# A radix-four cosine transform in a spectral layer, with its scaling moved to ScalarE and its loads put in another order

## The chip, the cores and the metric

One NeuronCore of a Trainium2 chip runs the whole program; the other cores are idle. The metric is the device time of one launch in microseconds (us), as the median of three runs. The engines are called PE (TensorE), DVE (VectorE), ACT (ScalarE), POOL (GpSimd) and SP (SyncE, which here only issues DMAs).

## The reference

The input is four images of 56 by 56 tokens with 128 channels. Two layers follow each other; each has a mixing step and a step on tokens, each behind a layer norm and with a residual. The change touches the token step of layer 0, a spectral filter:

```
Vf   = rfft(phi, n=8192, axis=0)                      # 16 filters
Uf_p = rfft(u, n=8192, axis=1)
Uf_m = rfft(u * sgn, n=8192, axis=1)                  # sgn = +1, -1, +1, ...
U_plus  = irfft(Vf * Uf_p)[:, :sl]
U_minus = irfft(Vf * Uf_m)[:, :sl] * sgn
out  = einsum('btkd,k,kde->bte', U_plus,  sigma**0.25, M_phi_plus)
out += einsum('btkd,k,kde->bte', U_minus, sigma**0.25, M_phi_minus)
out += three shifted copies of u times M_u            # i, i-1, i-2
```

This is done for four experts, on the first T, T/2, T/4 and T/8 tokens (T = 3136), and the four outputs are summed with weights from a softmax of `log_weights + gumbel`. Layer 0's other step is a windowed attention, layer 1 has a sum over rows and columns of the image and then a recurrence over all 3136 tokens, `y = sigmoid(wx_t + y @ V.T)`.

## The kernel before, in words

Activations lie with channels on the 128 partitions and tokens along the row: `X` (residual) and `N` (normed). The program is written out by hand, one instruction stream for each engine, joined by semaphores; nothing reorders it. Stages follow each other: layer norm and attention (to about 850 us), a norm, the spectral filter (905 to 2101 us), a norm, the line sums, a norm, and the recurrence (2346 us to the end).

The spectral filter has four parts.

*Forward transform.* The sequence of T tokens is cut into LPH = 4 interleaved phases of TAUS = 784 tokens. For each of 16 pairs of phase and image, and once ahead of them for the filters `phi` (17 rows, r = 0 to 16), the 784 tokens go through a transform of 784 complex frequencies with odd indices. PE turns the tokens first (`turn_tokens`, L685), so that 98 of them lie on the partitions; ACT copies them to `xt` (`keep_tokens`, L945). The transform is one radix-two step: tokens of even and of odd index (p) are multiplied with `table` into HALF = 392 cosines and 392 sines (`transform`, L697, 16 matmuls a row; each float32 matmul stands twice in the profile). ACT takes the odd part out of PSUM (`keep_part`, L953), and DVE adds and subtracts (`combine`, L1175 to L1178), which gives `u_f`; POOL issues the store of `u_f` to DRAM (L442). PE's next row waits on DVE's `u_made`.

*Matrices and filters, in the shadow of the forward transform.* DVE's stream has a fixed place for each step between the rows: it sums the four experts' matrices (`sum_experts`, L1185 and L1187, loads at L299), takes sums and differences for even and odd frequencies (L1251, L1252), finds the largest entries (`largest`), sends them to DRAM and back so that all partitions see them (L302, L304), and splits filters and matrices into two float16 parts each (`scales`, `split_filters`, `split`, L1221 and L1222; the last gives `m_split`). SP's queue first stacks the filters in `V_st` (25 DMAs, L312 to L319), then stores the split matrices and loads them back as rows, `m_rows` (L325 to L333). From `m_rows` ACT and DVE each turn half into `M_st` (L966, L1240, in rows n = 12 to 15).

*Spectral loop.* 49 chunks of 16 frequencies. PE forms the matrix of each frequency from `M_st` and the filters (`form`, L716, float16), ACT and DVE copy it to `G`, and PE applies it to the windows of `u` (`apply`, L733). PE does this in a hardware loop of 24 rounds with two chunks each; POOL prepares the filters and windows, SP loads and stores.

*Inverse transform.* For each of 16 pairs, SP loads `y_in` (L378), POOL adds and subtracts the two halves into `y_w` (L491, two instructions), PE multiplies with `untable` (L765, 16 matmuls of 392 columns) into PSUM, and DVE scales each of four spans of tokens (an expert sees only the first tokens) and adds it to `X` in one instruction for each span (L1301, eight a pair). `X` itself comes back from DRAM in four loads (`x_again`, L368), the first of them ahead of `y_in`.

## Time and profile before

| what | value |
|---|---|
| three runs, median (lowest to highest) | 4138.15 us (4116.75 to 4142.01) |
| the profiled execution: its own time / the span of its trace | 4140.02 / 4138.2 us |
| busy: PE / DVE / ACT / POOL | 3713.7 / 1432.8 / 1530.6 / 544.8 us |
| chain that ended last: PE / ACT / issue / DVE / DMA | 68% / 14% / 10% / 5% / 2% |
| mean clock granted to PE | 0.941 of 2.4 GHz |

The time of the profiled execution is 1.9 us above the median, so sums made on the trace can be set against the median as they are. PE's busy share is of a span in which it does very different work; what one stage is worth must be read from that stage alone.

### The profile page before, as it was taken

To read this page: it belongs to the slowest core of one execution; us is meant where nothing else is said; L and a number is where in the kernel's file an instruction comes from. 1 tells how busy PE (TensorE), PEld (TensorE's weight loads), DVE (VectorE), ACT (ScalarE), POOL (GpSimd) and SP (SyncE) were. 2 spreads that over 40 slices of the span, in tenths; PEclk is the share of its full clock that TensorE was granted. 3 is DMA by queue.
4 is the path that set the end of the run, shared out by engine and by line. 5 is a ranking of instruction groups with operands and counts; after the bars stand their busy time and mean duration, and the time that the engine had idled before them with its cause. 6 is when DMAs were issued, how large, how long until landed. Compare 5 with 4: busy or idle time off the path is not lost.

```text
span 4138.2 us, 153711 instructions
## 1 busy us (share of the span) xinstructions
PE 3713.7 (90%) x64489; PEld 2015.4 (49%) x64489; DVE 1432.8 (35%) x3342; ACT 1530.6 (37%) x5489; POOL 544.8 (13%) x567
## 2 busy tenths in 40 slices
PE   6989899989899999998986898889888898888988
PEld 3455555536588888886532333333333333333333
DVE  5565655765366666663268400000000000000000
ACT  3464554631355555552011432333222333222322
POOL 1011110100133333333402000000000000000000
PEclk8696978999999999999997999999999999999999
DMA  5000000023411112124300000000000000000000
GB/s 91 2 18 1 18 2 17 2 82 120 123 33 34 35 32 37 32 37 128 96 0 0 1 5 8 6 8 7 6 8 6 8 8 6 8 6 8 8 6 10
DMA packets 186386, 109.75 MB, mean 27 GB/s; under 512 B 121968, under 2 KB 173816, under 8 KB 183490
## 3 DMA queue, kind: packets, MB, share of 16 engines
q1 hardware_dynamic: 182956, 88.40, 9.0%
q0 software_dynamic: 2896, 13.64, 0.9%
q8 instruction: 407, 6.67, 0.7%
q14 instruction: 127, 1.04, 0.1%
HBM read 59.13 MB, written 42.14 MB: 24 GB/s over the span
## 4 chain that ended last, share of the span: by engine, by line
PE 68%; ACT 14%; issue 10%; DVE 5%; DMA 2%; SPq 1%; DVEq 0%; POOL 0%; ACTq 0%; POOLq 0%
PE bank L824 21%; ACT WORK L1007 12%; PE bank L733 10%; PE bank L716 9%; PE bank L765 4%; PE bank L619 4%; PE bank L697 3%; PE bank L597 3%; PE bank L634 3%; PE bank L828 2%; PE bank L542 2%; PE bank L585 2%; PE bank L557 1%; PE bank L802 1%; DVE N L1075 1%
## 5 line engine op out<-in xcount | busy, mean ns | idle before, releaser
L828 PE MATMUL bank<-spread_w 128*32 128x512 f16 x12544 | 1260.7, 383 | 0.0
L824 PEld LDWEIGHTS bank<-WORK,WT 128*32 128x32 f32 x25088 | 498.0, 109 | 1132.1 <-ACT WORK L1007 1053.6
L1007 ACT ACTIVATE WORK<-bank 128x4 f32<-128x4 f32 x3136 | 542.8, 173 | 1245.2 <-PE bank L824 1245.2
L824 PE MATMUL bank<-WORK,WT 128*32 128x4 f32 x25088 | 773.6, 184 | 213.0 <-issue 50.0
L1358 DVE COPY WORK<-bank 112x512 f32<-112x512 f32 x28 | 19.4, 691 | 1758.3 <-PE bank L812 1758.3
L1272 DVE COPY G<-bank 128x512 f32<-128x512 f32 x784 | 505.2, 686 | 253.1 <-PE bank L716 247.4
L976 ACT COPY G<-bank 128x512 f32<-128x512 f32 x784 | 421.7, 589 | 368.9 <-PE bank L716 368.7
L716 PE MATMUL bank<-V_c,M_st 118*128 118x128 f16 x6272 | 420.9, 220 | 7.1 <-POOL V_c L449 5.7
L733 PE MATMUL bank<-G,E 128*32 128x128 f32 x12544 | 422.2, 276 | 0.0
L716 PEld LDWEIGHTS bank<-V_c,M_st 118*128 118x128 f16 x6272 | 352.9, 98 | 86.0 <-issue 83.0
L828 PEld LDWEIGHTS bank<-spread_w 128*32 128x32 f16 x12544 | 376.6, 100 | 0.0
L733 PEld LDWEIGHTS bank<-G,E 128*32 128x32 f32 x12544 | 318.9, 109 | 40.1 <-issue 0.2
L507 POOL TENSOR_TENSOR WORK<-X,WORK 128x448 f32<-128x448 f32 x28 | 37.9, 1354 | 1863.7 <-ACT WORK L1007 1863.7
L597 PE MATMUL bank<-A 32*112 32x280 f32 x896 | 200.7, 531 | 12.5 <-DVE WORK L1122 4.2
L765 PE MATMUL bank<-untable,y_w 98*128 98x392 f32 x512 | 170.9, 497 | 19.3 <-POOL y_w L491 19.3
L871 ACT ACTIVATE SIDE<-N 128x448 f32 (+1 forms) x112 | 61.2, 577 | 342.6 <-DVE N L1075 342.4
L697 PE MATMUL bank<-table,xt 98*128 98x392 f32 x512 | 173.9, 499 | 10.8 <-ACT part L953 10.8
L1154 DVE COPY WORK<-bank 120x448 f32<-120x448 f32 x224 | 133.1, 621 | 94.8 <-PE bank L619 90.2
L435 POOL TENSOR_TENSOR WORK<-A,unit 128x280 f32<-128x280 f32 x112 | 73.0, 653 | 693.4 <-PE bank L604 479.3
L765 PEld LDWEIGHTS bank<-untable,y_w 98*128 98x128 f32 x512 | 98.3, 192 | 91.6 <-issue 21.6
L697 PEld LDWEIGHTS bank<-table,xt 98*128 98x128 f32 x512 | 97.5, 193 | 79.5 <-ACT xt L945 11.0
L902 ACT ACTIVATE A<-A,WORK 112x280 f32<-112x280 f32 x224 | 116.4, 521 | 51.1 <-DVE WORK L1126 51.1
(188 smaller groups left out, 3315.6 us busy)
## 6 DMA issues: line engine op xcount, KB each, us to landing
u_freq_d<-u_f POOLq DMA_DIRECT2D x16, 784.0 KB, 4.5
u_in<-u_freq_d SPq DMA_DIRECT2D x49, 256.0 KB, 3.0
y_freq_d<-y_out SPq DMA_DIRECT2D x196, 64.0 KB, 1.6
y_in<-y_freq_d SPq DMA_DIRECT2D x16, 784.0 KB
A<-in_x_dram SPq DMA_DIRECT2D x4, 1568.0 KB, 20.9
x_parked_d<-X SPq DMA_DIRECT2D x4, 1568.0 KB, 5.9
X<-x_parked_d SPq DMA_DIRECT2D x4, 1568.0 KB, 9.1
out_dram<-WORK SPq DMA_DIRECT2D x28, 224.0 KB, 2.5
```

The lines of the kernel that those rows point to most:

```text
L597: pe.matmul(bank[i % 3][0:TP, 0:NK], qT[p, t, :], kpad[p, r0:r0 + KR, c0:c0 + KC], start=True, stop=True).then_inc(qk_mm, 1)
L619: mm = pe.transpose(bank[3 + c][0:nr * KC, h * TP:(h + 1) * TP], logits[t % 2][:, h, kr * KC:(kr + nr) * KC], ident[0:TP, 0:TP])
L697: mm = pe.matmul(bank[2 * (1 - p) + n][0:rows, 0:HALF], left(p, c), table[:, p, c, n, :], start=(c == 0), stop=(c == FC - 1))
L716: mm = pe.matmul(bank[2 * (k % 2) + x // 4][:, 4 * PART * (x % 4):4 * PART * (x % 4 + 1)], M_st[0:64 + ROWS, E_BLOCK * k + x, :], V_c[s][0 ...
L733: mm = pe.matmul(bank[4 + s][32 * j:32 * j + 32, g * C:(g + 1) * C], left.rearrange("p m b n -> p (m b n)"), G[s][:, l % 2 * 2 + l // 2, 4 ...
L765: mm = pe.matmul(bank[unit % 4][:, 0:HALF], y_w[:, n % 2, p ^ r, r, c, :], untable[:, c, p, r, :], start=(r == 0 and c == 0), stop=(r == 1 ...
L824: mm = pe.matmul(bank[s][o:o + C // 4, B * t:B * t + B], WT[:, WV_R, o:o + C // 4], prev, start=False, stop=True, skip_group_check=True)
L828: pe.matmul(bank[6][o:o + C // 4, :], filler[:, o:o + C // 4], filler[:, 0:512], start=True, stop=True, skip_group_check=True)
L976: act.copy(g[:, :, E_BLOCK * k:E_BLOCK * k + 4], bank[2 * (k % 2)][:, :].rearrange("p (e n) -> p n e", e=4)).then_inc(g_kept_a, 1)
L1007: act.activation(ys[:, s, B * t:B * t + B], bank[s][:, B * t:B * t + B], ACT.Sigmoid).then_inc(y_ready, 1)
L1154: dve.tensor_copy(probsT[0:120, s, c, :], bank[3 + c][0:120, 0:CH]).then_inc(p_kept_v, 1)
L1272: dve.tensor_copy(g[:, :, E_BLOCK * k + 4:E_BLOCK * k + E_BLOCK], bank[2 * (k % 2) + 1][:, :].rearrange("p (e n) -> p n e", e=4)).then_inc ...
```

## The change

Both transforms take a second radix step: tokens go by their index modulo four, and the tables have QUART = 196 frequencies.

- *Forward.* `transform` has 8 matmuls a row in place of 16, with the same 392 columns (cosines and sines side by side). DVE's `combine` becomes `halve` (five additions of 392 columns, into a new tile `halves`), and POOL does the last step, `unfold` (seven additions or subtractions, from `halves` into `u_f` or `v_f`). PE's next row waits on `halved` rather than on `u_made`.
- *Order.* The first two expert sums stand ahead of all rows on DVE, the other steps one to four rows earlier than before, and the matrices are split ahead of the filters. SP sends the matrices (`m_d`, `m_rows`) ahead of the filters (`V_st`). DVE turns six pieces of `M_st` (n = 10 to 15), ACT two (n = 12, 14).
- *Inverse.* PE's 16 matmuls a pair have 196 columns. POOL forms only the differences (`y_half`, one instruction), DVE the sums (`sums_of`) and then a second step, `fold` (four instructions, into `y_w`). ACT scales the spans out of PSUM into a new tile `back`, four instructions for each of two halves, and DVE adds `back` to `X`, one instruction a half. The first load of `X` comes behind two loads of `y_in`.
- *Loop.* PE's spectral loop is marked with a hint for its back edge, and its first instruction is loaded at slot 0 of a block of the instruction fetch.

```diff
@@ forward, SP queue
+            sp.wait_ge(m_split, 1)
+            for par in range(2):
+                for h in range(2):
+                    sp.dma_start(m_d.ap()[par, h, 0:K]..., m16[:, par, h, :]).then_inc(m_stored, 16)
...
+                    sp.dma_start(m_rows[row:row + K + 2]..., m_d.ap()[par, h]).then_inc(m_stacked, 16)
             sp.wait_ge(v_split, 1)
...
-            sp.wait_ge(m_split, 1)
...
@@ forward, POOL
+            def unfold(r, rows, out):
+                pool.wait_ge(halved, r + 1)
+                a, b, c, d, minus_b = [halves[r % 2][0:rows, i] for i in range(5)]
+                quarter = [out[:, QUART * i:QUART * (i + 1)] for i in range(4)]
+                pool.tensor_tensor(quarter[0].rearrange("p j r -> p r j"), a, c, ALU.add)
+                pool.tensor_tensor(quarter[1][:, :, 0], b[:, 0], d[:, 1], ALU.add)
+                pool.tensor_tensor(quarter[1][:, :, 1], b[:, 1], d[:, 0], ALU.subtract)
...
+                pool.tensor_tensor(quarter[3][:, :, 1], minus_b[:, 1], d[:, 0], ALU.subtract).then_inc(u_made, 1)
+                pool.wait_ge(u_made, r + 1)
+            unfold(0, LPH * K, v_f[:, :, :])
             for n in range(LPH * B):
-                pool.wait_ge(u_made, n + 2)
+                if n >= 2:
+                    pool.wait_ge(u_stored[n % 2], 16 * (n // 2))
+                unfold(n + 1, C, u_f[:, n % 2])
                 pool.dma_start(u_d.ap()[n // B, n % B], ...).then_inc(u_stored[n % 2], 16)
@@ forward, PE
-                for p in (1, 0):
-                    if r and p:
+                for h in (1, 0):
+                    if r and h:
                         pe.wait_ge(p1_kept, r)
-                    if r and not p:
-                        pe.wait_ge(u_made, r)
-                    for n in range(2):
+                    if r and not h:
+                        pe.wait_ge(halved, r)
+                    for p in (2 * h, 2 * h + 1):
                         for c in range(FC):
-                            mm = pe.matmul(bank[2 * (1 - p) + n][0:rows, 0:HALF], left(p, c), table[:, p, c, n, :],
+                            mm = pe.matmul(bank[p][0:rows, 0:2 * QUART], left(p, c), table[:, p, c]...,
                                            start=(c == 0), stop=(c == FC - 1))
@@ forward, DVE
+            def halve(r, rows):
+                dve.wait_ge(p1_kept, r + 1)
+                dve.wait_ge(p0_mm, r + 1)
+                if r >= 2:
+                    dve.wait_ge(u_made, r - 1)
+                o = [halves[r % 2][0:rows, i]... for i in range(5)]
+                early, late = ([x[0:rows, 0:2 * QUART] for x in (bank[0], bank[1])], [part1[0:rows, n, :] for n in range(2)])
+                dve.tensor_tensor(o[0], early[0], late[0], ALU.add)
...
+                dve.tensor_tensor(o[3], early[1], late[1], ALU.subtract).then_inc(halved, 1)
...
+            sum_experts(0)
+            sum_experts(1)
+            halve(0, LPH * K)
+            sum_experts(2)
             for n in range(LPH * B):
+                halve(n + 1, C)
...
+                if n == 2:
+                    largest()
+                if n == 4:
+                    scales()
+                    split(m_a[:, :], ...)
                 if n == 5:
...
+                    split(mu_sum[:, :, :], ...).then_inc(m_split, 1)
+                if n == 6:
+                    split_filters()
+                if n >= 10:
+                    turn_matrices(n - 10)
@@ spectral loop, PE
-            with pe.Fori(0, CHUNKS // 2) as i:
+            with nc.Fori(0, CHUNKS // 2, engines=[mybir.EngineType.PE], hint_back_edge=True,
+                         head_slot={mybir.EngineType.PE: 0}) as i:
@@ inverse, DVE
+            def sums_of(n):
+                dve.wait_ge(y_loaded[n % 2], 16 * (n // 2 + 1))
+                y = y_in[:, n % 2].rearrange("i r (h k) c e -> i r h (k c e)", h=2)
+                dve.tensor_tensor(y_half[:, n % 2, 0]..., y[:, :, 0], y[:, :, 1], ALU.add).then_inc(y_summed, 1)
+            def fold(n):
+                dve.wait_ge(y_gapped, n + 1)
+                dve.wait_ge(y_summed, n + 1)
+                if n >= 2:
+                    dve.wait_ge(inv_mm, 2 * n - 2)
...
+                dve.tensor_tensor(rows(w, 0, 1), rows(y, 0, 6), rows(y, 1, 6), ALU.add)
...
+                dve.tensor_tensor(rows(w, 2, 5), rows(y, 4, -2), rows(y, 3, 2), ALU.subtract).then_inc(w_made, 1)
+            sums_of(0)
+            fold(0)
             for n in range(LPH * B):
+                if n + 1 < LPH * B:
+                    sums_of(n + 1)
+                    fold(n + 1)
...
-                        last = dve.scalar_tensor_tensor(out=image[:, lo:hi], in0=bank[(2 * n + p) % 4][:, lo:hi],
-                                                        scalar=nrm[:, 19 - r:20 - r], in1=image[:, lo:hi], op0=ALU.mult, op1=ALU.add)
-                    last.then_inc(inv_added, 1)
+                for h in range(2):
+                    dve.wait_ge(inv_scaled, 2 * n + h + 1)
+                    image = X[:, b * T:(b + 1) * T].rearrange("e (n p l) -> e l p n", p=4, l=LPH)[:, t, 2 * h:2 * h + 2]
+                    dve.tensor_tensor(image, image, back[:, n % 2, h], ALU.add).then_inc(inv_added, 1)
@@ inverse, POOL
-                    pool.wait_ge(inv_mm, 2 * n - 2)
+                    pool.wait_ge(w_made, n - 1)
...
+                pool.tensor_tensor(y_half[:, n % 2, 1]..., y[:, :, 0], y[:, :, 1], ALU.subtract).then_inc(y_gapped, 1)
```

Three places show what now stands on an engine. The first is POOL's stream at the start of the forward transform, from the end of the attention on. Before:

```order
L439 MEMSET ar_v 64x6272
L442 DMA u_freq_d<-u_f 128x1568 x16
L449 TENSOR_TENSOR V_c_84<-V_st,parity 118x128
L457 TENSOR_TENSOR turned_82<-u_in_76,twist_78 128x384
L460 TENSOR_TENSOR turned_83<-u_in_76,twist_78 128x384
```

After, the first row of tokens (the sixteen that follow read alike, and `V_c` comes behind the last):

```order
L453 TENSOR_TENSOR u_f<-halves_58 128x2x196
L454 TENSOR_TENSOR u_f<-halves_58 128x196
L455 TENSOR_TENSOR u_f<-halves_58 128x196
L456 TENSOR_TENSOR u_f<-halves_58 128x196
L457 TENSOR_TENSOR u_f<-halves_58 128x196
L458 TENSOR_TENSOR u_f<-halves_58 128x196
L459 TENSOR_TENSOR u_f<-halves_58 128x196
L467 DMA u_freq_d<-u_f 128x1568
```

POOL, which only issued DMAs in this stage, now has seven instructions ahead of each store, and all of them ahead of the loop's first filters.

The second is SP's queue between the exchange of the largest entries and the loads of the spectral loop. Before:

```order
L304 DMA nrm_top<-top_d 128x256
L312 DMA V_st<-v_65 16x1568 x2
L315 DMA V_st<-ar_v 1x16x196 x2
...
L319 DMA V_st<-ar_v 10x3136
L325 DMA m_split_d<-m_61 128x2048
L327 DMA m_split_d<-mu_55 128x128 x2
...
L332 DMA m_rows<-m_split_d 18x16384 x6
L333 DMA m_rows<-m_split_d 10x16384
```

After:

```order
L312 DMA nrm_top<-top_d 128x256
L317 DMA m_split_d<-m_63 128x2048
L319 DMA m_split_d<-mu_55 128x128 x2
...
L324 DMA m_rows<-m_split_d 18x16384 x6
L325 DMA m_rows<-m_split_d 10x16384
L333 DMA V_st<-v_67 16x1568 x2
L336 DMA V_st<-ar_v 1x16x196 x2
...
L340 DMA V_st<-ar_v 10x3136
```

The 25 small DMAs of the filters now stand behind the seven large ones of the matrices; both must have landed before the first piece of `M_st` is turned.

The third is DVE's stream in the inverse transform. Before, one pair of phase and image:

```order
L1301 SCALAR_TENSOR_TENSOR X_49<-bank0,nrm,X_49 128x49 x2
L1301 SCALAR_TENSOR_TENSOR X_49<-bank0,nrm,X_49 128x98
L1301 SCALAR_TENSOR_TENSOR X_49<-bank0,nrm,X_49 128x196
L1301 SCALAR_TENSOR_TENSOR X_49<-bank1,nrm,X_49 128x49 x2
L1301 SCALAR_TENSOR_TENSOR X_49<-bank1,nrm,X_49 128x98
L1301 SCALAR_TENSOR_TENSOR X_49<-bank1,nrm,X_49 128x196
```

After, one pair:

```order
L1339 TENSOR_TENSOR y_half_90<-y_in_89 98x1024
L1353 TENSOR_TENSOR y_w_91<-y_half_90 98x512
L1354 TENSOR_TENSOR y_w_91<-y_half_90 98x512
L1355 TENSOR_TENSOR y_w_91<-y_half_90 98x2x256
L1356 TENSOR_TENSOR y_w_91<-y_half_90 98x2x256
L1370 TENSOR_TENSOR X_49<-X_49,back_92 128x2x196 x2
```

Every instruction of DVE here had one operand in PSUM (`bank`) and one in SBUF; now each has two in SBUF.

## Rows read from the trace of the kernel before

**Rows 1.** Busy time of each engine in stretches: us; PE, PEld, DVE, ACT, POOL; PEclk, DMA, GB/s
```profile
904.76:1029.69 124.93, 124.93 (x438) 74.01 (x439) 61.64 (x80) 21.39 (x44) 5.77 (x9) 1.00 0.27 97
1012.50:1016.95 4.45, 4.45 (x15) 2.51 (x14) 4.31 (x6) 0.87 (x2) 0.00 (x0) 1.00 0.23 89
1040.00:1045.00 5.00, 5.00 (x22) 3.19 (x21) 1.98 (x4) 1.07 (x2) 0.34 (x1) 1.00 0.91 342
1131.00:1910.00 779.00, 778.88 (x18685) 662.56 (x18682) 523.40 (x817) 412.33 (x768) 295.43 (x335) 1.00 0.19 36
1910.00:1929.00 19.00, 0.00 (x0) 0.00 (x0) 0.63 (x1) 0.00 (x0) 4.60 (x3) 0.58 0.98 279
1929.00:2101.00 172.00, 170.94 (x512) 98.28 (x512) 40.79 (x128) 0.00 (x0) 69.96 (x31) 0.99 0.30 89
```

**Rows 2.** Groups by line and shape: busy us, mean ns, idle before and its releaser
```profile
L697 PE MATMUL bank<-table,xt 98*128 98x392 f32 x512 | 173.9, 499 | 10.8 <-ACT part L953 10.8
L765 PE MATMUL bank<-untable,y_w 98*128 98x392 f32 x512 | 170.9, 497 | 19.3 <-POOL y_w L491 19.3
L491 POOL TENSOR_TENSOR y_w<-y_in 98x1024 f32<-98x1024 f32 x32 | 74.6, 2353 | 118.6 <-PE bank L765 84.9 <-DMA y_in<-y_freq_d 33.7
L1301 DVE SCALAR_TENSOR_TENSOR X<-bank,nrm,X 128x196 f32<-128x196 f32 x32 | 18.2, 568 | 0.0
L1301 DVE SCALAR_TENSOR_TENSOR X<-bank,nrm,X 128x49 f32<-128x49 f32 x64 | 16.4, 302 | 149.6 <-PE bank L765 149.6
L1175 DVE TENSOR_TENSOR u_f<-bank,part 128x392 f32<-128x392 f32 x16 | 9.1, 568 | 100.5 <-PE bank L697 96.9 <-ACT part L953 3.6
L953 ACT COPY part<-bank 128x392 f32<-128x392 f32 x32 | 14.0, 489 | 70.2 <-PE bank L697 70.2
L1251 DVE TENSOR_TENSOR m_a<-m_acc 128x2048 f32<-128x2048 f32 x1 | 2.3, 2283 | 0.0
```

**Rows 3.** PE in order of time, forward transform: start us, us, what [idle before]
```profile
927.97 1.04 PE L685 MATMUL bank<-ident,N 128*98 128x128 f32 x8
...
1088.13 24.15 PE L697 MATMUL bank<-table,xt 98*128 98x392 f32 x64 [10.78 <-ACT part L953]
```

**Rows 4.** SP's queue in order of time
```profile
1034.72 1.40 SPq L325 DMA_DIRECT2D m_split_d<-m  x1
...
1045.91 3.31 SPq L332 DMA_DIRECT2D m_rows<-m_split_d  x6
```

**Rows 5.** DVE in order of time: the last split, the first turn of a matrix
```profile
1029.07 0.62 DVE L1222 SCALAR_TENSOR_TENSOR mu<-mu_sum,nrm,mu 128x384 f16<-128x384 f32 x1
...
1082.61 1.89 DVE L1240 COPY M_st<-m_rows 118x2048 f16<-118x2048 f16 x1 [15.42 <-DMA m_rows<-m_split_d]
```

**Rows 6.** An addition of two SBUF operands on DVE (least/median/most ns), POOL beside it
```profile
L1319 DVE TENSOR_TENSOR X<-X,N x4: 3410/3413/8228, 2201.9 to 2235.2; 128x3136 f32<-128x3136 f32 x4
...
2226.56 5.44 POOL L497 TENSOR_TENSOR N<-SIDE 128x3136 f32<-128x3136 f32 x1 [11.21 <-PE bank L783]
```

**Rows 7.** Waits, 1300 to 1880 us and 2346 us on: total us, times, longest
```profile
PEld bank L716 <- issue: 57.1, 288, 0.2
...
PE bank L824 <- issue: 50.0, 12, 4.5
```

**Rows 8.** Into and out of the inverse transform, SP and PE in order of time
```profile
1916.51 1.34 SPq L378 DMA_DIRECT2D y_in<-y_freq_d  x2
...
1929.18 56.06 PE L765 MATMUL bank<-untable,y_w 98*128 98x392 f32 x163 [19.30 <-POOL y_w L491]
...
2101.49 3.27 PE L542 MATMUL bank<-X,mean_w 128*128 128x448 f32 x8 [1.37 <-DVE X L1301]
```

**Rows 9.** PE in order of time where it waits about 2 us between batches
```profile
2307.33 5.52 PE L794 MATMUL bank<-N,WT 128*128 x14 [1.11 <-DVE N L1086]
2315.11 7.22 PE L794 MATMUL bank<-N,WT 128*128 x14 [2.25 <-DVE stats L1338]
```

**Rows 10.** The first and the last `apply`: ns least/median/most, first and last start
```profile
L733 PE MATMUL bank<-G,E x12544: 269/273/297, 1131.6 to 1909.6; 128*32 128x128 f32 x200
```

More of the change, by code:

```diff
@@ L55 @@
 TAUS = T // LPH
-HALF = TAUS // 2
+QUART = TAUS // 4
 FR = 98
-FC = HALF // FR
+FC = QUART // FR
 CHUNK = 16
@@ L984, in _ @@
             keep_blocks(CHUNKS - 1, 0)
+            for n in range(LPH * B):
+                for h in range(2):
+                    act.wait_ge(inv_mm, 2 * n + h + 1)
+                    if n >= 2:
+                        act.wait_ge(inv_added, 2 * n + h - 3)
+                    part = bank[2 * (n % 2) + h][:, 0:2 * QUART].rearrange("e (p n) -> e p n", p=2)
+                    for r, (lo, hi) in enumerate(spans(2 * LPH * h)):
+                        last = act.activation(back[:, n % 2, h, :, lo:hi], part[:, :, lo:hi], ACT.Copy, scale=nrm[:, 19 - r:20 - r])
+                    last.then_inc(inv_scaled, 1)
             norm(2, 0)
```

179 lines of the change are left out of this document (88 added, 91 removed).

## Prediction, made before the changed kernel had run

> **What bounds the kernel now.** I read the busy time of the engines in stretches first, then the groups by line, then the order of time around the two transforms. In the inverse transform PE is busy for 170.9 of 172.0 us while DVE has 40.8 and POOL 70.0 [rows 1]: PE is the bound, and a pair of phase and image costs 170.9 / 16 = 10.7 us [rows 2]. In the forward transform a row costs 173.9 / 16 = 10.9 us of matmuls [rows 2] and 1.0 for turning tokens [rows 3]; DVE works 61.6 of the first 125 us [rows 1], so PE is the bound there too, with one exception. The last split of the matrices ends at 1029.7 [rows 5], SP stores from 1034.7 and loads the rows from 1045.9 [rows 4], and DVE turns the first piece at 1082.6 after waiting 15.4 us for them [rows 5]. ACT waits for the same loads, and PE for ACT: 10.8 us, behind which 64 matmul records take 24.2 us in place of 64 x 0.34 = 21.7 [rows 2, 3], so a cold start costs about 2.4. The spectral loop is PE's alone, 778.9 of 779 us [rows 1]. Between it and the inverse PE does nothing for 19 us, with the DMA engines 98% busy [rows 1].
>
> So halving PE's work pays only down to whatever comes next, and what comes next has to be worked out.
>
> **The change, forward.** PE has half the matmuls at the same width: 5.4 + 1.0 = 6.4 us a row, 17 rows, about 109 us. That is not the end of the stage, which is the matrices' chain:
>
> (a) DVE until `m_split`. In the 125 us up to the last split DVE was busy for 61.6 [rows 1]. Ten combines of 1.98 us (four additions) [rows 1] and the filters' split of 4.3 [rows 1], which now stands behind, leave 37.5 us of sums, maxima and splits. Seven `halve` now stand ahead of the last split, five additions each at the combine's pace, 2.5 us: 17.5. PE's seven rows need 45 us, less than these 55, so DVE leads. I add 4 us for joints: the loads for the third expert can be issued only when the first is summed, and DVE waits here and there for a row's second half. And POOL, until now idle here, works beside it. What two such engines do to each other has a row: DVE's addition of two SBUF operands takes 3.41 us three times and 8.23 once, when it starts 0.5 us into a POOL addition of 5.44 [rows 6]. It lost what was left of POOL's instruction. POOL needs 2353 / 1024 = 2.3 ns a column [rows 2], so `unfold` has pieces of 0.45 and 0.9 us, some 3.6 to 4.5 a row; some 17 instructions of DVE before `m_split` have two SBUF operands and may each wait out one piece: 0 to 15 us, of which I take half, 7. `m_split` then comes 55 + 4 + 7 = 66 us after 904.8, at 971, 59 earlier than before.
>
> (b) SP. From the first store to the first turn took 1034.7 to 1082.6, 47.9 us [rows 4, 5]; nothing in it is changed, so the matrices are there at 1019. The filters' 25 DMAs now queue behind them. No row shows them there; from nothing (they land within the long loads) to 15 us, I take 3, as they are small: 1022. DVE stands at iteration n = 10 by then, and all of DVE's rows behind it wait.
>
> (c) From there to the first `apply`. Before, 1082.6 to 1131.6 [rows 5, 10], 49.0 us. Now: a turn 1.9, `halve` 2.5, half a PE row 2.7, three PE rows of 6.4, and the way from the last transform to the first `apply`, which was 1112.3 to 1131.6 [rows 3, 10], 19.3, to which `unfold` adds some 4.5: 50.1, and 2.4 for a cold PE, 53 in all. The first `apply` is at 1075 in place of 1131.6: **57 us gained**. Without any loss to POOL or in the queue 70; with both at their upper ends, and 5 more for a POOL that falls behind, 29.
>
> **The change, inverse.** PE's 16 matmuls have half the columns: 5.3 us a pair. DVE gets three new kinds of work. From 392 columns in 0.57 and 2048 in 2.28 us [rows 2] an addition costs 0.16 us and 1.04 ns a column, so `sums_of` takes 1.2, and `fold`, four of 512 that overlap as a combine's do, 2.5. The additions to `X` step over 16 elements; in the old ones, which step over 8, 49 columns took 302 ns and 196 took 568 [rows 2], 1.8 ns a column, so 392 take 0.9 (0.57 if the wider step cost nothing), two a pair. Together 5.5 us, a hair above PE. ACT's eight activations a pair are of at most 196 columns; copies of 512 took 0.53 (two in 1.07) [rows 1], so they stay under 4.3 us beside PE, and only the last lies on the path. POOL keeps one instruction of 2.35.
>
> Side by side that gives max(5.3, 5.5) and joints, 5.8 us a pair. But all six instructions of DVE now have two SBUF operands, and by the row of the long addition [rows 6] such an instruction and POOL's exclude each other: 5.5 + 2.35 = 7.9. I take 7.9, since the row is of the same kind of instruction on both engines; 5.6 and 9.0 are the ends. The Trainium skill says so as a rule (SBUF — State Buffer, section "SBUF: two separate sides"): a DVE instruction with two SBUF inputs and a GpSimd instruction that reads SBUF share a pair of ports that one holds for its whole length while the other blocks; the trace agrees with 8.23 against 3.41 us. It speaks against this change: with it the stage costs 15 x 2.1 = 32 us more than without.
>
> PE waits 2.6 of each 7.9 us then. Batches with about 2 us between them take 5.5 us or 7.2 [rows 9], the clock having fallen; 5.3 would become 6.9, still under 7.9, so I charge nothing.
>
> From the first matmul to the norm: 15 x 7.9 + 5.3, 2 for a cold start (163 records took 56.1 us [rows 8] in place of 163 x 0.334 = 54.4), 2 for the last scaling and addition: 128 us, against 1929.2 to 2101.5 [rows 8], 172.3: **45 gained**; 28 to 79 at the ends.
>
> **Gap before it.** The first load of `X` (1.6 MB) went ahead of `y_in`, issued at 1916.5 [rows 8]; at 279 GB/s [rows 1] that is 5.7 us, which now come later, beside matmuls. DVE's sums and POOL's differences take turns, and `fold` is as long as POOL's second instruction was: 1.4 us more on the path from `y_in` to PE. **3 gained**, with ends at 6 and -1.
>
> **The loop's place.** From 1300 to 1880 us PE's weight loads never wait longer than 0.2 us [rows 7], over some 18 back edges, so there is nothing to gain. The recurrence, whose body is much longer, has 12 waits of 50.0 / 12 = 4.2 us, one for each back edge taken [rows 7]; its code now lies elsewhere, and I count zero, with a few us either way. The Trainium skill (Runtime: NRT & Kernel Launch, section "Instruction fetch mechanics") says that a taken branch to a place out of the present window has to fetch it first; the recurrence agrees, and for the spectral loop the measurement decides.
>
> **Sum.** 4140.0 - 57 - 45 - 3 = 4035 us, set against the median of 4138.2 as it is.
>
> **Rivals.**
> - *POOL slips into DVE's waits.* The differences need only `y_in`, and POOL may run them while DVE waits for PE; 5.8 us a pair, 32 less: 4003. For it: DVE and PE are nearly even, so DVE does wait. Against it: [rows 6].
> - *The forward chain stays late.* The filters' DMAs end long after the matrices', or DVE loses more to POOL: the forward part gains 29 and not 57: 4063.
> - *The loop pays at its back edge.* If the hint or the new place makes each of the 23 back edges taken fetch at the recurrence's price, 23 x 4.2 = 97 us come back: 4132, no change. Against it: the body fits now, as its waits show.
> - *Slower.* The same place with two fetches, one behind the other, 8.4 us: 193, so 4228. The gain of 105 is gone from 4.6 us a back edge on, and from 6.4 the kernel is slower by over 1%.
> - *The rule on branches holds in the spectral loop too*, and its waits are hidden from these rows; the hint then takes 97 us away: 3938. Rows 7 speak against it.
>
> **How the numbers follow.** The forecast 0.56, POOL in DVE's waits 0.17, the late chain 0.16, one fetch 0.05, two 0.04, the rule 0.02. A measurement of this kernel can tell about 1% from no change, 41 us. Faster by over 1% are the forecast, the first two rivals and the last: 0.91; the same 0.05; slower 0.04. The range leaves out the loop's cases and the outer ends of the others: 3985 to 4085.
>
> **What would show it.** Forward: `m_split` near 971, the first turn near 1022 after a wait of 25 to 30 us on DVE, the first `apply` near 1075. Inverse: six DVE instructions and one of POOL in each 7.9 us, without overlap, some of DVE's stretched by up to 2.35; a period of 5.5 to 6 would prove the first rival. No wait over 1 us in the spectral loop. The prediction is wrong if PE's matmuls run at half clock through the forward rows, or if a step of POOL's unfolding proves much dearer than 2.3 ns a column.

## The result, and the profile after

| what | before | after |
|---|---|---|
| median of ten runs (lowest to highest); the first three of before are those named above | 4130.41 us (4116.75 to 4149.56) | 4055.22 us (4024.00 to 4063.01) |
| the profiled execution / its span | 4140.02 / 4138.2 us | 4038.72 / 4036.9 us |

The ratio is 0.9796, with a 95% interval of 0.9769 to 0.9824: between 73 and 95 us faster. Forecast were 4035 us, 3985 to 4085 and faster by over 1%; the median lies in the range, 20 us above the forecast. The medians and ranges below are over all runs of a kernel, but the ratios leave out runs more than 1.5% above its fastest (three of the ten of e5, whose trace is of one of them, and one of the four of e6). The two profiled executions are 101.3 us apart. Cut at the same places (first token turn, first and last `apply`, first matmul of the inverse, first matmul of the norm behind it, first step of the recurrence), that is:

| stretch | before | after | difference | forecast |
|---|---|---|---|---|
| start to first token turn (code unchanged) | 904.8 | 896.1 | -8.7 | 0 |
| first token turn to first `apply` | 226.8 | 176.4 | -50.4 | -57 |
| first to last `apply` | 778.0 | 781.5 | +3.5 | 0 |
| last `apply` to first matmul of the inverse | 19.6 | 18.2 | -1.4 | -3 |
| that to the norm | 172.3 | 121.1 | -51.2 | -45 |
| norms and line sums, to the recurrence | 244.8 | 246.1 | +1.3 | 0 |
| recurrence to the end | 1791.9 | 1797.5 | +5.6 | 0 |

From the first token turn on, the kernel is 92.6 us shorter. The first row is not the change's doing, and it is also the row in which executions differ (the run e12 below). First the view of busy time in stretches of the kernel after, as in [rows 1]; the first three are the forward part, cut at the last split and at the first turn of `M_st`.

```profile
core 0: us, PE busy (x) PEld busy (x) DVE busy (x) ACT busy (x) POOL busy (x), PEclk, DMA share, GB/s
896.00:962.50 66.50, 57.10 (x195) 33.05 (x196) 60.84 (x71) 15.55 (x32) 46.62 (x51) 0.90 0.35 126
962.50:1019.30 56.80, 36.47 (x135) 22.38 (x133) 20.61 (x31) 10.84 (x22) 27.68 (x45) 0.86 0.66 194
1019.30:1072.40 53.10, 35.00 (x216) 23.20 (x216) 35.14 (x48) 22.83 (x32) 38.69 (x50) 0.79 0.30 103
1300.00:1854.00 554.00, 551.61 (x13246) 469.18 (x13243) 369.01 (x576) 290.28 (x541) 204.82 (x233) 1.00 0.19 36
1854.00:1872.00 18.00, 0.30 (x9) 0.03 (x2) 6.55 (x7) 0.00 (x0) 6.26 (x2) 0.60 0.77 222
1872.00:1993.00 121.00, 101.23 (x512) 97.33 (x512) 105.64 (x108) 33.29 (x128) 36.90 (x14) 0.89 0.45 129
```

PE, which was busy for 170.9 of the inverse's 172 us, now has 101.2 of 121, and DVE 105.6: the bound has moved to DVE. In the 66.5 us up to the last split DVE has 60.8. The places that answer to [rows 3 to 5] and the first of [rows 10], from the order of time of PE and DVE, are:

```profile
896.07 1.11 PE L709 MATMUL bank<-ident,N 128*98 128x128 f32 x8 [0.71 <-DVE N L1122]
...
961.55 0.84 DVE L1262 SCALAR_TENSOR_TENSOR mu<-mu_sum,nrm,mu 128x384 f16<-128x384 f32 x1
...
1019.33 1.88 DVE L1280 COPY M_st<-m_rows 118x2048 f16<-118x2048 f16 x1 [23.70 <-DMA V_st<-ar_v]
...
1072.46 1.08 PE L757 MATMUL bank<-G,E 128*32 128x128 f32 x32
```

The last split ends 66.3 us after the first token turn, the first turn of `M_st` begins 56.9 later, and the first `apply` 53.1 after that. The first turn waited for a load of `V_st`, a filter's, and no longer for `m_rows` as in [rows 5]. Now a pair of the inverse, in the order of time of DVE, and below it the two instructions of POOL that fall into it, which answer to [rows 6]:

```profile
1919.59 1.62 DVE L1370 TENSOR_TENSOR X<-X,back 128x392 f32<-128x392 f32 x2
1921.07 1.27 DVE L1339 TENSOR_TENSOR y_half<-y_in 98x1024 f32<-98x1024 f32 x1
1922.43 0.69 DVE L1353 TENSOR_TENSOR y_w<-y_half 98x512 f32<-98x512 f32 x1
1923.03 2.85 DVE L1354 TENSOR_TENSOR y_w<-y_half 98x512 f32<-98x512 f32 x1
1925.81 0.68 DVE L1355 TENSOR_TENSOR y_w<-y_half 98x512 f32<-98x512 f32 x1
1926.41 0.68 DVE L1356 TENSOR_TENSOR y_w<-y_half 98x512 f32<-98x512 f32 x1
1927.01 1.58 DVE L1370 TENSOR_TENSOR X<-X,back 128x392 f32<-128x392 f32 x2
1928.47 3.35 DVE L1339 TENSOR_TENSOR y_half<-y_in 98x1024 f32<-98x1024 f32 x1
```

```profile
1922.48 2.86 POOL L515 TENSOR_TENSOR y_half<-y_in 98x1024 f32<-98x1024 f32 x1 [7.17 <-DMA y_in<-y_freq_d]
1928.31 2.43 POOL L515 TENSOR_TENSOR y_half<-y_in 98x1024 f32<-98x1024 f32 x1 [2.98 <-DMA y_in<-y_freq_d]
```

DVE has no pause in this pair. One instruction in each pair is longer by 2.1 us (2.85 for 0.69 here, 3.35 for 1.2 in the next), and each time POOL's subtraction has just begun. From 1921.07 to 1928.47 a pair takes 7.4 us.

### The profile page after: what moved, and what is told of

Same layout as the page of the kernel before. It is cut to its first block, busy times and chain, and to the rows that moved or that the text cites. A ratio compares the mean times of both kernels' runs of the same rounds, so it can differ in the third digit from the quotient of the medians.

```text
span 4036.9 us, 153497 instructions
## 1 busy us (share of the span) xinstructions
PE 3565.9 (88%) x64217; PEld 1966.5 (49%) x64217; DVE 1526.1 (38%) x3345; ACT 1556.8 (39%) x5615; POOL 605.8 (15%) x670
## 4 chain that ended last, share of the span: by engine, by line
PE 29%; ACT 13%; issue 6%; DVE 2%; DVEq 0%; POOL 0%; ACTq 0%; POOLq 0%
PE bank L850 21%; ACT WORK L1043 13%; PE bank L854 3%; PE bank L566 1%; PE bank L828 1%; PE bank L838 1%; PE bank L581 1%; DVE N L1111 0%; PE bank L820 0%; DVE sums L1379 0%; PE bank L572 0%; DVE sums L1378 0%; PE bank L790 0%; DVE X L1395 0%; ACT A L1032 0%
## 5 line engine op out<-in xcount | busy, mean ns | idle before, releaser
L850 PE MATMUL bank<-WORK,WT 128*32 128x4 f32 x25088 | 778.3, 184 | 209.2 <-issue 48.3
L928 ACT ACTIVATE WORK<-WORK 112x280 f32<-112x280 f32 x224 | 116.5, 521 | 47.8 <-DVE WORK L1162 47.8
L581 PE MATMUL bank<-SIDE,spread_w 128*128 128x448 f32 x224 | 106.6, 606 | 30.3 <-DVE SIDE L1116 28.5
L790 PE MATMUL bank<-untable,y_w 98*128 98x196 f32 x512 | 101.2, 364 | 35.7 <-DVE y_w L1356 35.5
L658 PE MATMUL bank<-WORK 120*32 120x112 f32 (+1 forms) x2688 | 117.7, 295 | 16.0 <-ACT N L947 13.2
L721 PE MATMUL bank<-table,xt 98*128 98x392 f32 x256 | 98.2, 537 | 34.0 <-DVE halves L1217 34.0
## 6 DMA issues: line engine op xcount, KB each, us to landing
u_freq_d<-u_f POOLq DMA_DIRECT2D x16, 784.0 KB, 4.6
y_in<-y_freq_d SPq DMA_DIRECT2D x16, 784.0 KB
A<-in_x_dram SPq DMA_DIRECT2D x4, 1568.0 KB, 19.6
```

Of the source, the lines that this page charges most:

```text
L581: pe.matmul(bank[5 + u % 3][:, 0:CH], spread_w[:, u, :], S2[:, 1, :], start=True, stop=True).then_inc(ln_spread, 1)
L658: mm = pe.matmul(bank[7][h * HD:(h + 1) * HD, at:at + TP], v_win[0:nr * KC, t % 2, c, h * HD:(h + 1) * HD], probsT[0:nr * KC, t % 2, c, h ...
L850: mm = pe.matmul(bank[s][o:o + C // 4, B * t:B * t + B], WT[:, WV_R, o:o + C // 4], prev, start=False, stop=True, skip_group_check=True)
L928: last = act.activation(logits[s][:, h, :], logits[s][:, h, :], ACT.Exp, bias=aneg[:, 4 * s + h:4 * s + h + 1], accum_out=aden[:, q % 2, t ...
```

## The experiments

Each kernel is the changed one with one edit. Its trace was cut at the same places; a ratio is to the kernel before, on the same chip.

| run | median us (ratio, 95%) | to first `apply` | loop | gap | inverse | recurrence |
|---|---|---|---|---|---|---|
| changed kernel | 4055.2 (0.9769 to 0.9824) | 176.4 | 781.5 | 18.2 | 121.1 | 1797.5 |
| e12, the same again | 4051.6 (0.9735 to 0.9864) | 179.9 | 783.1 | 18.5 | 119.5 | 1797.1 |
| e5, inverse of before | 4095.7 (0.9827 to 0.9915) | 176.8 | 784.0 | 18.3 | 173.3 | 1798.5 |
| e2, no POOL in the inverse | 4034.0 (0.9728 to 0.9821) | 178.8 | 782.0 | 15.0 | 109.2 | 1797.0 |
| e3, scaled spans in PSUM | 4040.5 (0.9718 to 0.9852) | 181.4 | 784.6 | 18.2 | 117.9 | 1797.3 |
| e4, free pieces first | 4039.5 (0.9751 to 0.9859) | 175.5 | 781.4 | 18.0 | 121.5 | 1794.8 |
| e6, five pieces on ACT | 4028.9 (0.9615 to 0.9808) | 172.6 | 781.5 | 18.5 | 121.5 | 1795.7 |
| e11, filters ahead of matrices | 4039.9 (0.9735 to 0.9902) | 179.2 | 781.8 | 18.7 | 121.8 | 1797.9 |
| e1, plain spectral loop | 4079.8 (0.9837 to 0.9946) | 175.8 | 778.5 | 18.1 | 121.5 | 1833.5 |
| e8, plain, recurrence at slot 0 | 4047.1 (0.9701 to 0.9818) | 176.5 | 779.8 | 18.4 | 119.5 | 1797.2 |
| e7, hint on PE's recurrence | 4029.8 (0.9687 to 0.9806) | 178.2 | 782.0 | 17.9 | 119.0 | 1772.9 |
| e9, hint on PE's and ACT's | 4016.7 (0.9670 to 0.9795) | 181.0 | 782.5 | 18.7 | 119.7 | 1757.1 |
| e10, e2 + e6 + e9 | 3994.6 (0.9634 to 0.9741) | 175.3 | 783.1 | 15.6 | 111.2 | 1757.2 |

Medians of four runs move by some 15 us without a cause in these stretches (e11 lies 15 below the changed kernel, though its forward part is 2.8 longer and no other stretch over 1.5 shorter), so the verdicts rest on the stretches. These vary too. Nine traces have the forward part of the changed kernel (e12, e5, e2, e3, e1, e8, e7, e9 and its own), and in them the first `apply` comes at 175.8 to 181.4 us; the nine that share its inverse have 119.0 to 121.8. An edit whose stretch stays within these ends has shown nothing by its time alone. Part of the spread in the forward part has a place: at the entry of the marked spectral loop (hint and slot) PE sometimes stands for 2.3 to 3.7 us with no releaser named (`issue`), in e12, e2, e3, e9 and e10 of the eleven traces with the mark and in none of the three without. The last `form` ahead of the first `apply`, in the changed kernel and in e12:

```profile
1071.47 1.05 PE L740 MATMUL bank<-V_c,M_st 118*128 118x128 f16 x16 [1.08 <-POOL V_c L474]
```

```profile
1108.65 1.86 PE L740 MATMUL bank<-V_c,M_st 118*128 118x128 f16 x16 [3.73 <-issue]
```

The five unedited forward parts without this wait have 175.8 to 178.2. What decides whether it comes stays open.

**Which stretch varies (e12).** No edit.

> The changed kernel once more, unchanged, to see which stage differs from execution to execution. Theory (the stage ahead of the first token turn alone, whose code no kernel here touches, varies, with the clock that PE is granted in the attention): first token turn anywhere between 877 and 927 us, as in the ten traces so far, and every stage behind it within 4 us of the first trace of this kernel: 176, 781, 18, 121, 246 and 1797 us. Rival (the inverse or the forward rows run at half clock in some executions): one of these stages over 10 us longer.

The first token turn came at 930.5 us and not at 896.1, 3.5 past the range expected; the stretches behind it agree within 3.5 us. The windows of the attention, of e12 and then of the shortest start (e6, 877.3 us), differ in the granted clock, which stands ahead of the DMA share:

```profile
300.00:500.00 200.00, 189.71 (x1407) 108.95 (x1406) 108.90 (x465) 98.31 (x324) 18.29 (x28) 0.72 0.03 10
700.00:850.00 150.00, 146.56 (x1229) 87.51 (x1229) 83.47 (x397) 82.58 (x284) 15.70 (x24) 0.68 0.01 2
```

```profile
300.00:500.00 200.00, 184.98 (x1510) 106.14 (x1509) 120.90 (x516) 107.49 (x356) 20.87 (x32) 0.84 0.03 10
700.00:850.00 150.00, 138.52 (x1211) 75.53 (x1209) 108.79 (x385) 90.66 (x274) 18.41 (x21) 0.97 0.07 22
```

Of the 37.2 us between the two traces of this kernel, 34.4 lie ahead of the first token turn. So the spread of the runs, 4024 to 4063, belongs for the most part to the attention, which no edit touches; why its clock differs stays open.

**The two halves apart (e5).** The radix-two inverse of before behind the new forward part: 392-column matmuls, both halves on POOL, scaling and addition in one instruction on DVE, `x_again(0)` ahead of `y_in`.

> The changed kernel with the inverse transform of before (16 matmuls of 392 columns a pair, both halves on POOL, DVE scales and adds, the first load of X ahead of y_in); forward transform, order and loop are the new ones. Theory (the inverse alone is worth 51 us, the gap 1.4, as the two traces say): inverse 172 us, time of the changed kernel's profiled execution + 52 = 4091 us. And if the changed kernel's executions fall into two groups 22 us apart (4024 to 4038 and 4051 to 4063) because PE in the new inverse, which waits in every pair, is granted half the clock for longer in some of them, this kernel, in whose inverse PE never waits, has no such two groups: its times lie within 15 us, at 4091 +- 10. Rival: the groups come from the forward rows or the attention, and stay: times near 4091 and near 4113.

The inverse took 173.3 us, so the new one is worth 52 and the forward part its 50 without it; the median came within 5 us of the 4091 expected. The gap is that of the changed kernel, although the first load of `X` stands ahead of `y_in` again: what the later load gives there is lost again on the way to PE (under "Gap" below). The runs still spread, 4058 to 4125, so the new inverse is not what spreads them; they do not form the two groups that the rival named.

**What sets the pair of the inverse (e2, e3).** e2:

```diff
@@ DVE, sums_of
                 dve.tensor_tensor(y_half[:, n % 2, 0]..., y[:, :, 0], y[:, :, 1], ALU.add).then_inc(y_summed, 1)
+                dve.tensor_tensor(y_half[:, n % 2, 1]..., y[:, :, 0], y[:, :, 1], ALU.subtract).then_inc(y_gapped, 1)
@@ POOL: its loop over n goes
```

> The changed kernel, but in the inverse transform DVE forms the differences too, and POOL nothing. Theory (DVE's instructions on two SBUF operands and POOL's exclude each other): the period of 7.4 us is DVE's 5.4 and some 2 that POOL takes from it; without POOL, DVE needs 1.2 + 1.2 + 2.4 + 1.6 = 6.4 us a pair, no instruction of it is stretched, the period is 6.5 to 6.8 us, and the stage from the first matmul to the norm 106 to 110 us instead of 121: some 12 us faster. Rival (they do not exclude each other; the chain from DVE over PE and ACT back to DVE, or the loads of y_in, set the period): 1.2 us more on DVE give a period of 7.4 (nothing) to 8.7 us (20 us slower).

One instruction more on DVE, and the stage is 109.2 us, 10 to 13 below the nine traces with POOL's half (111.2 in e10). Nothing else was edited, so POOL's work cost DVE more than it spared. The groups by line and shape of e2 (mean ns in the last column before the bar) show no instruction stretched:

```profile
L1364 DVE TENSOR_TENSOR X<-X,back 128x392 f32<-128x392 f32 x32 | 26.0, 844 | 12.6 <-ACT back L1011 12.6
L1333 DVE TENSOR_TENSOR y_half<-y_in 98x1024 f32<-98x1024 f32 x15 | 18.3, 1222 | 0.0
L1331 DVE TENSOR_TENSOR y_half<-y_in 98x1024 f32<-98x1024 f32 x15 | 18.3, 1220 | 0.0
L1347 DVE TENSOR_TENSOR y_w<-y_half 98x512 f32<-98x512 f32 x15 | 10.4, 692 | 0.5
```

e3 leaves POOL its work and takes SBUF away from the other operand of the additions:

```diff
-    last = act.activation(back[:, n % 2, h, :, lo:hi], part[:, :, lo:hi], ACT.Copy, scale=...)
+    scaled = bank[4 + 2 * (n % 2) + h][:, 0:2 * QUART].rearrange("e (p n) -> e p n", p=2)
+    last = act.activation(scaled[:, :, lo:hi], part[:, :, lo:hi], ACT.Copy, scale=...)
...
-    dve.tensor_tensor(image, image, back[:, n % 2, h], ALU.add).then_inc(inv_added, 1)
+    dve.tensor_tensor(image, image, scaled, ALU.add).then_inc(inv_added, 1)
```

> The changed kernel, but ACT writes the scaled spans into four free PSUM banks instead of the SBUF tile back; POOL forms the differences as before. DVE's two additions to X then have one SBUF operand and one in PSUM, as halve in the forward part, whose 85 instructions all took 0.54 to 0.57 us beside a busy POOL. Theory (only instructions of DVE on two SBUF operands and POOL's exclude each other): 3.6 us of DVE (sums and fold) and POOL's 2.35 a pair must still take turns, 5.95 us, the additions may lie beside POOL: the period falls from 7.4 to between 6.0 and 6.9, the stage from 121 to 98 to 113 us. Rival (any DVE instruction with an SBUF operand takes turns with POOL): 121, no change.

The stage took 117.9 us, outside what the theory gave and only 1.1 below the shortest of the nine traces with `back`, though its mechanism shows. The same groups of the changed kernel, and then of e3:

```profile
L1370 DVE TENSOR_TENSOR X<-X,back 128x392 f32<-128x392 f32 x31 | 30.8, 1024 | 11.8 <-ACT back L1019 11.8
L1339 DVE TENSOR_TENSOR y_half<-y_in 98x1024 f32<-98x1024 f32 x15 | 24.8, 1653 | 0.0
L1354 DVE TENSOR_TENSOR y_w<-y_half 98x512 f32<-98x512 f32 x15 | 21.0, 1402 | 0.0
L1353 DVE TENSOR_TENSOR y_w<-y_half 98x512 f32<-98x512 f32 x15 | 14.4, 958 | 1.7 <-issue 0.5
```

```profile
L1372 DVE TENSOR_TENSOR X<-X,bank 128x392 f32<-128x392 f32 x32 | 25.9, 836 | 13.2 <-ACT bank L1020 13.1
L1340 DVE TENSOR_TENSOR y_half<-y_in 98x1024 f32<-98x1024 f32 x15 | 25.6, 1707 | 0.0
L1354 DVE TENSOR_TENSOR y_w<-y_half 98x512 f32<-98x512 f32 x15 | 20.4, 1360 | 1.7 <-issue 0.5
L1355 DVE TENSOR_TENSOR y_w<-y_half 98x512 f32<-98x512 f32 x15 | 16.7, 1113 | 0.0
```

The additions are free of POOL now (836 ns, before 1024). But POOL starts when `y_in` lands, and so does DVE's run of sums and `fold`; of the 376 ns that the two additions of a pair gained, 167 came back there (`fold`'s first two, L1354 and L1355, take 2473 ns in place of 2360, `sums_of` 1707 in place of 1653). To be spared, POOL's work would have to start later, which was not tried.

**The matrices' chain (e4, e6, e11).** In e4 DVE turns the last and the first piece of `M_st` first, which do not lie where `v16` or `ar_v` lay, and does not wait for the filters' loads there (ACT's two pieces move to the places that are left):

```diff
-                dve.wait_ge(v_stacked, 16 * 25)
-                lo = 32 + 16 * n
+                if n < 2:
+                    dve.wait_ge(v_split, 1)
+                else:
+                    dve.wait_ge(v_stacked, 16 * 25)
+                lo = (112, 0, 48, 64, 80, 96)[n]
```

> The changed kernel, but DVE turns first the two pieces of M_st that lie where neither the split filters nor their scales lay (the last and the first); these wait for the matrices' loads alone, and ACT and DVE take the other six later. Theory (the chain from the last split to the first turn is 57 us and not 48 because the filters' 25 DMAs land well behind the matrices'): the first turn 6 to 10 us earlier against the first token turn, at 113 to 117 us instead of 123, the next one not before 123; a row of 6.1 us is done in between, and the first apply comes about 6 us earlier. Rival (the matrices' own loads are late, slowed by POOL's faster stores of u_f): the first turn at 121 to 123 us, nothing gained.

The first turn came 118.2 us after the first token turn (1003.7 - 885.5) and not 123.3: the filters cost 5 of the chain, 50.8 from the last split remain. But the first `apply` came at 175.5, 0.3 below the shortest unedited forward part. POOL (order of time, e4) has no pause there: a row takes 7.0 us, one `unfold` instruction in each losing 1.7 beside DVE's copy into `M_st`. Nor could POOL begin sooner: the row ahead had waited 4.57 us for the store of an earlier `u_f` and began 119.6 us after the first token turn, where the changed kernel's began at 117.8. (There POOL waits 19.9 us for such stores, while SP moves the matrices.)

```profile
1005.12 1.33 POOL L453 TENSOR_TENSOR u_f<-halves 128x392 f32<-128x392 f32 x1 [4.57 <-DMA u_freq_d<-u_f]
...
1019.44 1.05 POOL L453 TENSOR_TENSOR u_f<-halves 128x392 f32<-128x392 f32 x1
...
1022.12 2.35 POOL L457 TENSOR_TENSOR u_f<-halves 128x196 f32<-128x196 f32 x1
...
1025.89 0.57 POOL L467 DMA_DIRECT2D u_freq_d<-u_f  x1 [0.30 <-POOL u_f L459]
1026.48 1.04 POOL L453 TENSOR_TENSOR u_f<-halves 128x392 f32<-128x392 f32 x1
```

e6 keeps that and gives five of the eight pieces to ACT (n = 11 to 15), three to DVE (n = 10, 11, 15):

> The changed kernel with the free pieces of M_st turned first, as in the run before it, and DVE turning only three pieces (n = 10, 11, 15), ACT five (n = 11 to 15, 3.8 us each, of which ACT has 4.1 free in a row). In that run the first turn came at 118 and not 123 us, but the first apply at 175.5 and not 176.4: POOL's unfold then had no pause over its last six rows, 7.0 us a row, 1.7 of them lost in each row beside DVE's turn. Theory (POOL is now the bound of the tail, and loses to DVE's copies): without four of the copies POOL needs 5.5 us a row, PE's 6.15 become the bound, and the first apply comes 3 to 5 us earlier, at 170 to 173 us after the first token turn. Rival (PE or the stores of u_f set the pace of these rows): 175 to 176, as there.

The first `apply` came at 172.6, 2.9 earlier than in e4 and 3.2 below the shortest unedited forward part (175.3 in e10, with a wait of 3.3 at the loop's entry where e6 has 1.0), and POOL's rows follow each other in 5.5 to 6.4 us, with pauses in which it waits for DVE:

```profile
1010.46 1.01 POOL L453 TENSOR_TENSOR u_f<-halves 128x392 f32<-128x392 f32 x1 [1.17 <-DVE halves L1217]
...
1016.17 1.01 POOL L453 TENSOR_TENSOR u_f<-halves 128x392 f32<-128x392 f32 x1 [0.44 <-DVE halves L1217]
...
1022.32 1.01 POOL L453 TENSOR_TENSOR u_f<-halves 128x392 f32<-128x392 f32 x1 [0.88 <-DVE halves L1217]
```

e11 undoes the order alone: filters split at n = 4, matrices at n = 5 and 6, and SP's blocks swapped back.

> The changed kernel with the old order of the two: DVE splits the filters right after the scales (n = 4) and the matrices one row later (n = 5 and 6), and SP stacks the filters ahead of the matrices' stores. All else is new. Theory (the changed order saves DVE's 9 us of filter work ahead of the last split, and pays 6 for filters that land behind the matrices): the last split 7 to 10 us later than 66 after the first token turn, SP's 25 filter DMAs (17.5 us of issue) done at about the same time, the chain from the last split to the first turn 48 to 52 us and not 57, so the first turn at 123 to 128 us in place of 123 and the first apply at 176 to 181. Rival (the filters' issues on SP are still running when the matrices are split): the first turn at 130 or later.

```profile
969.34 0.62 DVE L1262 SCALAR_TENSOR_TENSOR mu<-mu_sum,nrm,mu 128x384 f16<-128x384 f32 x1
...
1017.28 1.88 DVE L1280 COPY M_st<-m_rows 118x2048 f16<-118x2048 f16 x1 [24.17 <-DMA m_rows<-m_split_d]
```

From the last split to the first turn there are 47.3 us (before it was 47.9 from SP's first store, and 52.9 from the split), but the split ends at 78.6 after the first token turn (969.96 - 891.4) and not at 66.3. The first turn comes 125.9 us after the first token turn, 1.1 to 3.6 later than in the nine traces with the new order; the first `apply`, at 179.2, lies within their spread. The new order is worth that little at the first turn, and no gain behind it is shown.

**Loop and recurrence (e1, e8, e7, e9).** e1 writes the spectral loop as before:

```diff
-            with nc.Fori(0, CHUNKS // 2, engines=[mybir.EngineType.PE], hint_back_edge=True,
-                         head_slot={mybir.EngineType.PE: 0}) as i:
+            with pe.Fori(0, CHUNKS // 2) as i:
```

> The changed kernel with PE's spectral loop written as in the kernel before (no hint, no slot); nothing else differs. Theory (the place of the loop is worth nothing): first to last apply 778 to 782 us, as in both kernels, no wait of PE's weight loads over 2.5 us in the loop, and the time of the changed kernel, 4055, within 15 us. Rival (hint or place spare one fetch at each of 23 back edges, at the recurrence's 4.2 us): 23 waits of about 4.2 us, first to last apply 875 us, time 4152. Rival with the other sign (hint or place cost something): first to last apply shorter by the 3.5 us that the changed kernel's loop is longer than before's.

The loop itself is 3 us shorter without the mark (778.5, and 779.8 in e8, against 781.4 to 784.6 with it). Most of that is not at its back edges, where no wait shows, but at its end, where PE stands for 2.4 us in the changed kernel and for 0.3 in e1. Yet the kernel is slower: the recurrence, which nobody edited, takes 36 us more. Of the view of waits (total us, times, longest; `issue` means that the profile names no releaser), PE's on the recurrence's matmuls, in the changed kernel, then in e1:

```profile
PE bank L850 <- issue: 48.3, 24, 3.5
```

```profile
PE bank L849 <- issue: 89.8, 24, 5.0
```

Two waits for each of the 12 back edges; the first round of e1 shows 4.3 and 2.8 us, half a step apart, the changed kernel 3.5 and 0.7, five steps apart, and before there was one of 4.2 [rows 7]. e8 keeps the plain loop and sets the recurrence's first instruction to the start of a block (`head_slot` 0, no hint):

> The spectral loop plain, as in the run that made the recurrence 36 us longer, and the recurrence loop's first instruction loaded at slot 0 of a block (no hint). There each back edge was followed by two waits, 4.3 and 2.8 us, half a step apart; in the changed kernel by 3.5 and 0.7, five steps apart; before, by one of 4.2. Theory (it is the place of the recurrence's first instruction in a block that decides: near a block's end the next block is wanted before it is there; at a block's start its load is hidden): one wait of 3.5 to 4.3 us for each back edge, 42 to 52 us in all, the recurrence back at 1790 to 1800 us, the time at the changed kernel's, and the spectral loop at 778. Rival (the spectral loop's mark itself does something to the later loop): waits of 90 us and 1833 us stay.

```profile
PE bank L849 <- issue: 54.4, 12, 4.8
```

One wait a back edge, 1797.2 us: the place of the recurrence decides, and the spectral loop's mark mattered through where the code behind it lies. That loads of code are behind these waits shows in the DMA packets that the profile counts as instructions: in the recurrence one queue has 331 in the changed kernel, before and in e8, but 343 in e1, one more for each of the 12 back edges. e7 adds `hint_back_edge=True` to PE's recurrence loop in the changed kernel, e9 to ACT's as well:

> The changed kernel with the hint for the back edge on PE's recurrence loop as well; no slot is set there. Theory (PE's 24 waits of 48 us in all in the recurrence are fetches of code after each of the 12 back edges taken, which a hint ahead of the branch can start early): the waits fall from 48 to under 15 us, the recurrence from 1797 to 1750 to 1765 us, the kernel 35 to 48 us faster. Rival (the hint does not act on a body of this length, or the waits are not fetches): waits of 48 to 60 us, the same time; with the code shifted by one instruction, at most the 36 us slower that the run without the spectral loop's mark showed.

> The changed kernel with the hint for the back edge on the recurrence loop of PE and on that of ACT. With the hint on PE alone, PE's waits of 48 us became waits of ACT for its own code (12 of 33 us in all, PE waiting for ACT 24 times, 30 us), and the recurrence took 1772.9 us in place of 1797.5. Theory (both engines fetch after each back edge, ACT's fetch was hidden behind PE's): with both hints no wait of over 1 us is left at the back edges, and the recurrence takes 1743 to 1755 us. Rival (ACT's 33 us are something else, its semaphore or its first table): 1770 to 1775 us, as with PE's hint alone.

The waits of PE and of ACT in e7, then of PE in e9:

```profile
PE bank L850 <- ACT WORK L1043: 30.2, 24, 2.4
...
ACT WORK L1043 <- issue: 33.2, 12, 3.0
```

```profile
PE bank L850 <- issue: 10.1, 13, 1.9
PE bank L850 <- ACT WORK L1043: 3.6, 12, 0.4
```

With PE's waits gone, ACT's own at the back edges, hidden behind them until then, became the wait (e7 gained 25 of the 35 to 48 expected); with both hints 40 us are gone, the recurrence at 1757.1, 2 us above what was expected, since some 1.1 us of waiting are left at each back edge (13.7 / 12). The packets agree: 320 and not 331 in that queue in e7 and e9, and 5 and not 65 in a second one in e9, whose hint on ACT is all that e7 lacks.

**Together (e10).**

> All that helped together: hints on the recurrence loops of PE and ACT, sums and differences of the inverse on DVE alone, two free pieces of M_st first and five pieces on ACT. If the parts add up, the forward part is 172 to 175 us from the first token turn to the first apply, the gap 15, the inverse 109, the recurrence as in the run with both hints, and the time 18 us below that run: 3980 to 4000 us if both hints act, about 4005 to 4020 if only one does. Rival (parts interfere: the code of PE lies elsewhere, the spectral loop or the norms lose): a stage other than these longer by over 5 us.

3994.6 us: the parts add up within 3 us a stage (the forward part misses by 2.7, with the wait at the loop's entry), and no unedited stage leaves its spread. It beats both kernels.

## Why the prediction held, and where it did not

- *(a) DVE until the last split:* 66 forecast, 66.3 measured. DVE was busy for 60.8 of 66.5; the one long wait, 4.7, was for PE's second half of a row, which PE could begin only when DVE, behind the maxima, had done the row before; 4 were put down for joints. Against their lengths before, the sums, scales and splits lost some 6 us beside POOL, 7 being forecast.
- *(b) SP's chain: the step that was mis-sized.* "I take 3" for the filters' DMAs, with 15 as the upper end; it was 9 (56.9 against 47.9, both from SP's first store, which now follows the split at once). e4 divides them: the matrices land 3 us later (50.8) than when nothing queues behind them (47.3 in e11), and the filters 6 behind these. This is the smaller part of the rival "the forward chain stays late": the forward part gained 50, between 57 and its 29.
- *(c) First turn to first `apply`:* 53 forecast, 53.1 measured, but not by the working; that the number fits is luck. It had PE's rows of 6.4 in it. In fact POOL's `unfold` runs on behind PE (the last transform ends at 1046.5, POOL's last instruction of `unfold` at 1056.2), and DVE's six copies into `M_st` slow POOL; e4 and e6 show it. That the bounds had "5 more for a POOL that falls behind" is no substitute: a fix aimed at (b) alone (e4) gained 0.3 to 2.7, against the five traces alike, and not 6.
- *Inverse:* 7.9 us a pair forecast, 7.4 measured, 51 us gained and not 45. The mechanism is shown: e2 takes POOL away and gains 12, e3 frees two instructions. The size was off since POOL's subtraction costs DVE 2.1 us and not its whole 2.35, and the strided additions 0.8 and not 0.9. The rival with POOL in DVE's waits (5.8) is out. PE's clock was left at nothing; it was granted 0.89 of full speed there, and PE still waited.
- *Gap:* 3 forecast, 1.4 measured. The later load of `X` gave 2.1 to 3.6 of the 5.7 put down for it: `y_in` lands 5.8 us after its issue, 7.9 before and 9.4 in e5. But from there to PE's first matmul it takes 8.2 us (1863.91 to 1872.15) and 4.8 in e5, 3.4 more and not the 1.4 forecast, since POOL's first subtraction and DVE's `fold` met there too; without POOL (e2) it takes 5.0, and the gap is 15.0.
- *The loop's place:* zero forecast. Against before the spectral loop lost 3.5 us and the recurrence 5.6, within "a few us either way". At the spectral loop's end PE waits 2.1 to 4.9 us in the eleven traces with the mark, and 0, 0.3 and 1.6 in the three without. The recurrence's 5.6 are not in its waits (48.3, before 50.0): PE is busy there for 1582.8 us and not 1573.3, and why stays open. But the reason given for a few us was too weak: the same code with a plain loop loses 36 more in the recurrence (e1). The bound on this step was mis-sized, and that the mark kept the loss away is luck. No wait of 4.2 at the spectral loop's back edges appeared with the mark or without, which puts out the three rivals on it.
- *Sum:* 105 forecast, 92.6 in the traces from the first token turn on: the forward part 6.6 short, the two loops 9.1, the gap 1.6, norms 1.3; the inverse 6.2 more, which hides a third of the misses. Two ends do not follow from their terms: the forward part's 70 and 29 come to 67 and 32, and the gap's 5.7 less 1.4 is 4.3 and not 3. The median is 75 lower and not 92.6; the interval reaches to 95, and the attention moves single executions by more than that. Whether the changed kernel also has a slower attention is not shown.

## What to carry to other kernels

When a change halves the work of the engine that sets the end, price what the next engines do to each other, not only what each does: here two engines of elementwise work take turns, and moving all of the inverse's to the faster one was quicker than sharing it. A chain's length says nothing of what its shortening gains until the engine behind it is known (e4). And code that is not edited can change its time by its place: look at the waits after each back edge of every long loop and at its entry and end, and try the hint on all engines that run it.

## What was not expected of the hardware

Not only instructions with two SBUF operands take turns with POOL. DVE's float16 copies from SBUF to SBUF, with one operand, do: `unfold`'s first instruction took 2.57 us beside one and 1.0 alone, and POOL's issue of the store of `u_f` 1.71 and not 0.57. The Trainium skill (SBUF — State Buffer, section "SBUF: two separate sides") counts a DVE instruction in a two-port mode among those that hold the shared ports; the trace agrees, with 2.57 against 1.0, if this copy runs in such a mode, which no row shows. `halve`, with PSUM as one operand, is not touched: 0.54 to 0.57 us for each of its 85 instructions.

```profile
1023.50 1.92 DVE L1280 COPY M_st<-m_rows 118x2048 f16<-118x2048 f16 x1
...
1037.30 1.92 DVE L1280 COPY M_st<-m_rows 118x2048 f16<-118x2048 f16 x1
```

```profile
1023.73 2.57 POOL L453 TENSOR_TENSOR u_f<-halves 128x392 f32<-128x392 f32 x1 [4.68 <-DVE halves L1217]
...
1037.64 1.71 POOL L467 DMA_DIRECT2D u_freq_d<-u_f  x1 [0.30 <-DVE halves L1217]
```

A string of short POOL instructions can cost one long DVE instruction more than a single one: the second half of the filters' split took 6.11 us beside them in the changed kernel and 1.84 in e11, where POOL was idle; in e11 it was the second half of a matrix's split that met them, 6.61 us for 2.35 before.
